# Experts' up product: chunks in pairs, the last 64 input features as products of 64 rows

**Trace summary.** How to read it: one execution, slowest core, us unless ns; L and a number is a source line. 1 busy time by engine, 2 the same in 40 slices (tenths; PEclk the granted TensorE clock), 3 DMA queues, 4 the chain that set the end, 5 groups by cost and what they waited for, 6 DMA issues and landing times. The chain is left out here.

```text
span 2088.5 us, 46697 instructions
## 1 busy us (share of the span) xinstructions
PE 1906.6 (91%) x15392; PEld 1649.6 (79%) x15392; DVE 1344.0 (64%) x4451; ACT 1156.4 (55%) x2670; POOL 761.4 (36%) x702
## 2 busy tenths in 40 slices
PE   3899479999999999999999999972999999999997
PEld 3897267777777777777777777752999999999997
DVE  4222458988889898989898989842444444444442
ACT  2554346666666666666676766622545454454542
POOL 4100011343434343444444444431344443444444
PEclk9999759999999999999999999985999999999999
DMA  9862300111111111111111111115778878787884
GB/s 249 161 132 60 75 9 18 30 33 29 33 29 33 29 33 29 33 29 33 29 33 29 33 29 33 34 30 152 175 185 183 190 176 194 173 195 178 187 186 91
DMA packets 211702, 187.47 MB, mean 90 GB/s; under 512 B 52532, under 2 KB 192792, under 8 KB 211544
## 3 DMA queue, kind: packets, MB, share of 16 engines
q1 hardware_dynamic: 179480, 157.11, 28.3%
q0 software_dynamic: 32112, 29.23, 9.7%
HBM read 140.31 MB, written 48.09 MB: 90 GB/s over the span
## 5 line engine op out<-in xcount | busy, mean ns | idle before, releaser
L1633 POOL DMA_INDIRECT out<-task_out,task_ids x159 | 266.5, 1676 | 390.8 <-DVE task_out L1566 334.9
L1675 PE MATMUL psum<-task_w,task_hidden 128*128 128x192 f32 x1908 | 318.9, 326 | 0.5 <-DVE task_out L1564 0.5
L1675 PEld LDWEIGHTS psum<-task_w,task_hidden 128*128 128x128 f32 x1908 | 308.9, 190 | 0.8 <-issue 0.8
L1176 POOL DMA_INDIRECT dispatched<-rows,dest x192 | 220.0, 1146 | 106.7 <-issue 55.2
L1342 PE MATMUL psum<-back_t,w 96*128 96x273 f32 x1024 | 249.3, 396 | 2.5 <-ACT back_t L1039 2.5
L1342 PEld LDWEIGHTS psum<-back_t,w 96*128 96x128 f32 x1024 | 194.6, 191 | 52.3 <-ACT qk L995 7.9
L1592 ACT ACTIVATE task_w_hi<-task_w 128x768 fp32r<-128x768 f32 x106 | 83.8, 838 | 258.0 <-DMA task_b<-expert_b 258.0
L1602 ACT ACTIVATE task_hidden<-psum,task_b 128x384 f32<-128x384 f32 x318 | 182.2, 580 | 78.9 <-PE psum L1664 77.8
L1139 POOL TENSOR_TENSOR v_ext<-v,gate_tmp 91x576 f32<-91x576 f32 x32 | 37.3, 1165 | 406.1 <-DVE gate_tmp L710 406.1
L1564 DVE TENSOR_TENSOR task_out<-psum,task_b 128x192 f32<-128x192 f32 x159 | 56.8, 358 | 147.2 <-PE psum L1675 147.2
L352 PE MATMUL psum<-w_class,pixels_t 128*128 128x192 f32 (+1 forms) x840 | 140.6, 334 | 11.9 <-DVE pixels_t L255 11.9
(11 more groups left out here) (217 smaller groups left out, 4506.5 us busy)
## 6 DMA issues: line engine op xcount, KB each, us to landing
task_w<-in_ffn_w SPq DMA_DIRECT2D x53, 576.0 KB, 4.3
task_w<-in_ffn_w SPq DMA_DIRECT2D x53, 384.0 KB, 4.5
task_w<-in_ffn_w SPq DMA_DIRECT2D x106, 192.0 KB, 4.5
pixels<-in_x SPq DMA_DIRECT2D x28, 672.0 KB, 12.1
task_rows<-dispatched SPq DMA_DIRECT2D x53, 288.0 KB, 3.4
h<-tokens SPq DMA_DIRECT2D x34, 204.8 KB
h_again<-tokens SPq DMA_DIRECT2D x34, 204.8 KB
out<-h SPq DMA_DIRECT2D x32, 204.8 KB
```

The lines of the kernel that those rows point to most:

```text
L1176: PO.indirect_dma_start(out=mem.xs, out_offset=bass.IndirectOffsetOnAxis(ap=di[:, t.lane, q, j:j + 1], axis=0), in_=row[:, t.lane, j, q, : ...
L1633: nc.gpsimd.indirect_dma_start(out=out, out_offset=bass.IndirectOffsetOnAxis(ap=ids[:, u % 4, q:q + 1], axis=0), in_=ys[:, p, q, :], in_of ...
L1675: last = MM(DOWN[q % 2][:, 0:D], hid[:, p, m, q * 128:(q + 1) * 128], w2[:, p, m, :], start=(m == 0), stop=(m == NM - 1))
```

**Starting point.**

- time, median of 3 (lowest, highest): 2089.86 us (2089.43, 2096.1)
- time of the profiled execution: 2090.61 us
- span of the profiled execution: 2088.5 us
- TensorE busy in the span: 1906.6 us (91%)
- TensorE's weight loads busy: 1649.6 us (79%)
- VectorE busy: 1344.0 us (64%)
- ScalarE busy: 1156.4 us (55%)
- GpSimd busy: 761.4 us (36%)
- mean granted TensorE clock: 0.961

**Computes.**

```python
E, C, F, K = (8, 192, 768, 2)
probs = jax.nn.softmax(flat @ router_w.T)
top_w, top_i = jax.lax.top_k(probs, K)
top_w = top_w / top_w.sum(-1, keepdims=True)
for e in range(E):
    w_e = jnp.sum(top_w * (top_i == e), axis=-1)[:, None]
    h = jax.nn.gelu(flat @ w1[e] + b1[e], approximate=False)
    out = out + w_e * (h @ w2[e] + b2[e])
```

**Patch.** The chunks of the up product are taken in pairs. For each chunk of a pair come the three products of the first 128 features. Then come the three products of the last 64 features, now of 64 rows each, in turn for one chunk (partitions 0 to 63) and for the other (partitions 64 to 127). The tail's input is kept as a high and a low tile, each with both copies, so VectorE makes the low part for 128 partitions. TensorE waits once for the two banks of a pair.

```diff
-        xts = [sb(f"task_x_t_{n}", [128, 2, T], f32r) for n in ("hi", "lo", "tail")]
+        xts = [sb(f"task_x_t_{n}", [128, 2, T], f32r) for n in ("hi", "lo", "tail_hi", "tail_lo")]
...
-                tail = xts[2][KT:2 * KT, p, :]
-                V.tensor_tensor(tail, X[1][KT:2 * KT, 0:T], tail.bitcast(f32), ALU.subtract).then_inc(xt_lo, 1)
+                V.tensor_tensor(xts[3][:, p, :], X[1][:, 0:T], xts[2][:, p, :].bitcast(f32), ALU.subtract).then_inc(xt_lo, 1)
...
-                parts = [(0, 0, 0), (0, 1, 0), (0, 0, 1), (1, 0, 2), (1, 1, 2)]
-                for m in range(NM):
+                parts = [(0, 0), (1, 0), (0, 1)]
+                for m in range(0, NM, 2):
                     if m >= 4:
-                        pe.wait_ge(gelu, j * NM + (m - 3))
-                    for n, (kk, w, x) in enumerate(parts):
-                        last = MM(UP[m % 4][:, 0:T], w1s[w][:, p, kk, m * 128:(m + 1) * 128], xts[x][:, p, :],
-                                  start=(n == 0), stop=(n == len(parts) - 1))
-                    last.then_inc(l1, 1)
+                        pe.wait_ge(gelu, j * NM + (m - 2))
+                    for k in (m, m + 1):
+                        for n, (w, x) in enumerate(parts):
+                            MM(UP[k % 4][:, 0:T], w1s[w][:, p, 0, k * 128:(k + 1) * 128], xts[x][:, p, :], start=(n == 0), stop=False)
+                    for n, (w, x) in enumerate(parts):
+                        for d in range(2):
+                            k, r = m + d, slice(d * KT, (d + 1) * KT)
+                            last = MM(UP[k % 4][:, 0:T], w1s[w][r, p, 1, k * 128:(k + 1) * 128], xts[2 + x][r, p, :],
+                                      start=False, stop=(n == len(parts) - 1))
+                            if n == len(parts) - 1:
+                                last.then_inc(l1, 1)
```

**After the run.** Slower: a run takes 1.6% more time than it did.

The changed kernel takes 2124.12 us (median of 4, 2122.79 to 2125.53), the kernel before 2090.48 us beside it: ratio 1.0155, 95% interval 1.0136 to 1.0175. It is slower by 34 us.

The account below looks back on a forecast made before the run. TensorE was taken to bound the expert stage. Shape changes lose 1.05 us a task against 0.52 gained, net 0.53, or 28 us over 53 tasks: 2118 us, slower by 1.3%, range 2076 to 2160 us.

Parts of the forecast that it names:

- TensorE alone sets the end: Expert stage: TensorE busy for all of over 250 us at 2.4 GHz, VectorE and ScalarE for less than half.
- The other changes: Expert stage: low part of the tail for 128 rows instead of 64, and gelus in twos, should be hidden.
- two halves (products of 64 rows, one on each half of the array) fill one slot: Up step: six 64-row products fill three slots, saving 0.174 us a pair, 0.52 us a task, 28 us over 53 tasks.
- a change of shape costs 0.35 us in and out: Up step: into the half shape and out three times a task, 3 x 0.35 = 1.05 us lost.
- 0.19 in and 0.16 out: Attention: 24 32-row records took 0.68 us against 0.49 four abreast; 8 full-height records behind them 1.46 against 1.30.
- The rival: Up step: half the array continues while the other loads; 28 us saved, 10 paid, 2072 us; faster by over 0.3%: 0.20.

**Why the prediction was right, and which term was too small.**

The measured cause: in the middle of the expert stage TensorE is busy all the time, and the new order makes it go between products of 128 rows and products of 64 rows six times in each of the 53 tasks. A change costs 0.19 us on average (0.16 to 0.21), about 61 us in all. The products of 64 rows save three slots a task (a slot is the 0.174 us from the start of one product of 384 columns to the next), and that brings back only 26 to 28 us. The kernel went from 2090.48 to 2124.12 us.

- **Forecast: TensorE alone sets the end.** Right. It is busy for all of a 250 us window at full clock before and after, and waits once, for 0.5 us, from 1580 us on. The other changes are hidden, as forecast: the kernel before with the chunks in pairs and the coarser waits alone took 2089.01 us, ratio 0.9996 (0.9984 to 1.0008); and with pairs, the larger low part and nine products of 128 rows for each pair (which leave part of the tail's sum out) it even took 2062.82 us.
- **Forecast: two halves (products of 64 rows, one on each half of the array) fill one slot, 0.52 us a task, 28 us in all.** Right. In the trace two records of 64 rows start every 0.17 us. With nine slots for each pair of chunks and no change of shape the kernel ran 26 us faster than before (ratio 0.9871, 0.9848 to 0.9894). With both chunks' products on the same half of the rows, the period of a task grew by 1.55 us, nine slots, so in the changed kernel nothing was lost in the overlap. The Trainium skill's page "TensorEngine Tiling (Array Packing)" gives up to twice the rate for a contraction of at most 64 (Theoretical Speedup). This trace shows the full factor: two products in the 0.17 us of one.
- **Forecast: a change of shape costs 0.35 us in and out, 1.05 us a task.** The mechanism is right, the size too small: this is the term that was mis-sized. Inside the up product the way in and the way out cost 0.20 us each; only the last way out of a task, into the transposes, cost 0.16. That makes 1.16 us by the timeline, and 12.37 - 11.75 + 0.52 = 1.14 by the period of a task. Times 53 the miss is 5 to 6 us, which is the distance from the forecast 2118 us to 2124. The 0.35 was read in the attention, from products in plain fp32 with other widths. It was called 0.19 in and 0.16 out, but each stretch began at the start of the first product of a new shape, so each holds the later part of one change and the earlier part of the next; only the sum is a price. And the 0.19 took for granted that four products of 32 rows overlap fully, which no run shows. Why the attention gives a little less stays open.
- **The rival: changes that cost 0.03 us, and 2072 us.** It did not come, as the rows show no weight load of the new shape ahead of its own product: at a change the load starts 0.26 us after the load before it has ended, together with its own product, near the end of the last product of the old shape. Moving the middle pair's halves in front of its full products, four changes a task instead of six with the same products, gave 2101.75 us, 22 us back for 106 changes, 0.21 each. The Trainium skill's page "TensorEngine Tiling (Array Packing)" states that changing the tiling mode, not just the tile, drains the engine (Tiling Modes, Key Properties). The trace agrees, and gives the price here: about 0.10 us before the first product of the new shape and 0.10 us behind it. The second part also followed, without a change of shape, where a product and its weight load had waited for a gelu together (a step of 0.28 us instead of 0.17), so it goes with a weight load that was not made ahead. That the first part is the array emptying is a reading that no run tested.

**What to carry to other kernels.**

Price a split of the array by its changes, not by its products alone: here a way in and out cost up to 0.40 us, as much as 2.3 products of 384 columns, and a block of halves (products of 64 rows) that saved one product could not earn it. By an estimate from these prices, which no run here tried, halves pay when many stand in a row: a block must save at least three such products, three times as many as a pair of chunks did. Even with the blocks of two pairs joined, so that a task had four changes, the kernel took 2101.75 us, 0.6% more than the one before.

**What the runs showed of the hardware that was not expected.**

Inside the up product the cost of a change is the same whether it goes from 128 to 64 rows or back, and it shows in two equal parts, 0.27 and 0.28 us where 0.17 is the rule; a reader who looks only at the first gap finds half of it. Between products of 64 rows nothing of it appears: on the same half, one behind another, they keep the step of 0.17 us with their weights loaded ahead (a load at 1880.85 us for a product at 1881.02), and two blocks of halves that meet show no seam.

A broken step alone is not the sign of a change of shape, though. In the kernel before, where every product has 128 rows, the first one of each up step, behind the plain fp32 products of the down step, shows one too:

```profile
1801.30 0.48 PE L1664 MATMUL psum<-task_x_t_hi,task_w_hi 128*128 128x384 f32 x1
1801.61 0.34 PE L1664 MATMUL psum<-task_x_t_hi,task_w_lo 128*128 128x384 f32 x1
```

The second product starts 0.31 us after the first instead of 0.17. The changed kernel has the same step there, so it has no part in the difference; its cause was not tested.
